# Eight 16-row DMAs in place of one 128-row DMA for each main load

### What is the reference?

```python
mask = (x > 0).astype(emb_w.dtype)
ev = mask @ emb_w
rowsq = jnp.sum(emb_w * emb_w, axis=1)
sum_sq = mask @ rowsq
second = 0.5 * (jnp.sum(ev * ev, axis=-1) - sum_sq)
linear = g_bias + mask @ bias_w
return linear + second[:, None]
```

### What was edited?

Each of the eight main loads is issued as eight DMAs of 16 consecutive partitions (rows 0 to 15, 16 to 31, and so on), all on the same queue and with the same semaphore, and VectorE waits for eight times the count. The bytes, the slots and the smaller loads behind are the same.

```diff
+ROWS_AT_ONCE = 16
...
             for c in range(CHUNKS):
                 if c >= SLOTS:
                     sp.wait_ge(s_mask, pieces_to[c - SLOTS])
-                sp.dma_start(slot[c % SLOTS], in_dram(first_tile[c], CHUNK)).then_inc(s_ring[c % SLOTS], 16)
+                for r0 in range(0, P, ROWS_AT_ONCE):
+                    rows = slice(r0, r0 + ROWS_AT_ONCE)
+                    sp.dma_start(slot[c % SLOTS][rows, :],
+                                 in_dram(first_tile[c], CHUNK)[rows, :]).then_inc(s_ring[c % SLOTS], 16)
...
-                        dve.wait_ge(s_ring[s], (r + 1) * 16)
+                        dve.wait_ge(s_ring[s], (r + 1) * (16 * P // ROWS_AT_ONCE))
```

### What did one profiled run look like?

How to read it: one execution, slowest core, us unless ns; L and a number is a source line. 1 busy time by engine, 2 the same in 40 slices (tenths; PEclk the granted TensorE clock), 3 DMA queues, 4 the chain that set the end, 5 groups by cost and what they waited for, 6 DMA issues and landing times.

```text
span 199.2 us, 3221 instructions
## 1 busy us (share of the span) xinstructions
PE 68.9 (35%) x1264; PEld 58.1 (29%) x1264; DVE 110.6 (56%) x96; ACT 1.7 (1%) x3; POOL 0.2 (0%) x4
## 2 busy tenths in 40 slices
PE   0000136303720571057006700760175017527374
PEld 0000025203620451046005500650164016426263
DVE  0699769207910990098019702960395049458696
ACT  2000000000000000000000000000000000000000
POOL 0000000000000000000000000000000000000000
DMA  6999999999999999999999999999999999989992
GB/s 220 477 421 421 447 461 447 447 474 434 447 421 421 421 421 421 421 421 421 421 421 474 447 447 447 474 434 434 421 421 421 421 403 403 484 382 447 392 398 69
DMA packets 2593, 83.31 MB, mean 418 GB/s; under 512 B 416, under 2 KB 672, under 8 KB 928
## 3 DMA queue, kind: packets, MB, share of 16 engines
q1 hardware_dynamic: 2592, 83.30, 97.2%
HBM read 83.30 MB, written 0.00 MB: 418 GB/s over the span
## 4 chain that ended last, share of the span: by engine, by line
DMA 76%; DVE 11%; PE 6%; issue 3%; DVEq 2%; SPq 1%
DMA x_ring<-x_all 76%; DVE masks L127 11%; PE acc L199 6%; DVEq L127 1%; DVEq L149 1%; SPq L107 0%; DVEq L146 0%; SPq L98 0%; DVE sums L177 0%; SPq L94 0%; DVE y L185 0%; DVE sums L182 0%
## 5 line engine op out<-in xcount | busy, mean ns | idle before, releaser
L127 DVE TENSOR_SCALAR masks<-x_ring 128x2048 bf16 (+1 forms) x78 | 91.4, 1216 | 80.0 <-DMA x_ring<-x_all 78.7
L199 PE MATMUL acc<-weights,masks 128*128 (+1 forms) x1240 | 67.6, 222 | 103.9 <-DVE masks L127 103.9
L199 PEld LDWEIGHTS acc<-weights,masks 128*128 128x128 bf16 x1240 | 57.1, 120 | 114.3 <-issue 114.0
L210 PE MATMUL acc<-weights,ones 1*128 1x51 bf16 x8 | 0.5, 217 | 23.9 <-DVE weights L141 23.9
L210 PEld LDWEIGHTS acc<-weights,ones 1*128 1x128 bf16 x8 | 0.4, 112 | 23.9 <-DVE weights L141 23.9
L132 DVE TENSOR_TENSOR left<-raw 128x2528 f32<-128x2528 f32 x1 | 2.8, 2794 | 5.8 <-DMA raw<-w_all 5.8
L138 DVE TENSOR_TENSOR left<-raw,weights 128x1343 f32<-128x1343 f32 x2 | 3.1, 1558 | 0.1
L137 DVE CAST weights<-raw 128x1343 bf16<-128x1343 f32 x2 | 3.1, 1554 | 0.1
L141 DVE TENSOR_TENSOR weights<-left,weights 128x2686 bf16<-128x2686 f32 x1 | 3.0, 2957 | 0.0
L133 DVE TENSOR_REDUCE emb_sq<-left 128x158 f32<-128x2528 f32 x1 | 2.8, 2786 | 0.0
L193 ACT ACTIVATE sums<-sums 128x64 f32<-128x64 f32 x1 | 0.3, 256 | 194.5 <-DVE sums L177 194.5
(11 more groups left out here) (7 smaller groups left out, 1.0 us busy)
## 6 DMA issues: line engine op xcount, KB each, us to landing
x_ring<-x_all SPq DMA_DIRECT2D x1, 6272.0 KB, 24.2
x_ring<-x_all SPq DMA_DIRECT2D x1, 4096.0 KB, 14.6
x_ring<-x_all SPq DMA_DIRECT2D x1, 2048.0 KB, 19.1
raw<-w_all SPq DMA_DIRECT2D x1, 1343.0 KB, 6.0
x_ring<-x_all SPq DMA_DIRECT2D x1, 1024.0 KB, 21.1
x_ring<-x_all SPq DMA_DIRECT2D x1, 512.0 KB, 21.9
x_ring<-x_all SPq DMA_DIRECT2D x1, 256.0 KB, 22.1
x_ring<-x_all SPq DMA_DIRECT2D x1, 192.0 KB, 22.0
```

Source lines behind the costliest of these rows:

```text
L127: return nc.vector.tensor_scalar(masks[m][:, cols], x, 0.0, None, ALU.is_gt)
L199: last = nc.tensor.matmul(acc[:, j, 0:PARTS * COLS], mask[:, j * P:(j + 1) * P], w, start=False, stop=stop)
L210: nc.tensor.matmul(acc[:, j, 0:PARTS * COLS], ones[:, :], weights[0:1, TILES + 1, :, :].rearrange("p k c -> p (k c)"), start=True, stop=Fa ...
```

### How fast was the old version?

| | |
|---|---|
| time, median of 3 | 200.6 us |
| the profiled execution, its own time | 200.51 us |
| its span | 199.2 us |
| busy: DVE / PE / PEld / ACT | 110.6 / 68.9 / 58.1 / 1.7 us |
| DMA read from HBM | 83.30 MB, 418 GB/s over the span |
| chain that ended last | DMA 76%, DVE 11%, PE 6% |

### What did the forecast say?

The prediction took the DMA engines to bound the kernel; eight chunks at 1.6 times 19.35 us add 93 us, 200.6 + 93 = 293 us, range 215 to 450 us.

### What happened to the run time?

The edit cost 221.1% of the run time.

The changed kernel takes 643.7 us (median of four executions, 643.31 to 647.47) where the kernel before takes 200.61 us: 3.211 times as long, 95% interval 3.198 to 3.224. The profiled execution has a span of 646.0 us.

What follows compares the result with a forecast made beforehand.

Steps and rivals of the forecast that it cites:

- The bound: In the main loads: the DMA engines bound the kernel, packets filling 97.2% of their span, a chunk taking 19.35 us at 434 GB/s.
- The cost of the added issues: In issuing each chunk: seven more issues of about 0.33 us, 2.3 us, hidden because a chunk is issued 9.4 us early.
- The shared way: In the main loads' writes: sixteen neighbouring partitions share a way into the memory, so engines wait for each other; no separate size.
- an engine that gets a little ahead finds the next rows free: In the main loads: engines drift apart, no further than two slots allow, so the loss from waiting is only partial.
- the factor of 1.6: On each chunk's load time of 19.35 us: a judgement that no row sizes, 93 us more; bounds 1.1 and 2.6.
- The rival that happened: In the main loads: engines never drift apart, four to a way, a chunk takes 77 us, 665 us total; chance one in ten.
- The way to the other side: In the main loads: each engine is held by its own 27 GB/s, not where it writes; time stays 200.6 us; no-difference chance 0.08.

### Why was the prediction wrong?

**Main cause.** The eight DMAs of a chunk make all sixteen DMA engines write the same sixteen neighbouring partitions of SBUF, the core's memory, at once. These have four ways into it, so four engines share each, and a row of 64 KB takes 9.365 us on an engine in place of 2.418 us. Eight rows make 74.9 us a chunk in place of 19.35 us; eight times the difference is about 445 us, and 443 us were measured. What isolates it is the place written: with the same eight DMAs, the same row sizes and the same rows of DRAM, but each DMA writing partitions 8 apart (two engines to a way), the kernel took 370.4 us.

**The bound: right.** It was said that the DMA engines bound the kernel, a chunk taking 19.35 us at 434 GB/s. After the change they bound it still: they have a packet in hand for 99.4% of the span, at 113 GB/s over the main loads, and VectorE waits 523.0 us for them, where it waited 78.7 us.

**The cost of the added issues: right.** The seven issues more per chunk were taken as hidden behind the loads. With eight DMAs per chunk that each write all 128 partitions, the kernel took 205.1 us, 4.5 us over the kernel before, smaller packets included.

**The shared way: right, but too narrow.** The prediction expected that neighbouring partitions share a way and that engines wait for each other there. Reading rows from other places of DRAM but writing the same sixteen partitions left the kernel at 639.7 us, so it is the writing. "Neighbouring" was too narrow: with two DMAs of 64 rows per chunk, each over half of the partitions, the kernel took 370.3 us, as it did with 16 rows that lie 8 apart. A map in which partitions 32 apart are on the same way explains both.

**The step that failed: "an engine that gets a little ahead finds the next rows free, so they should drift apart ...; the loss is then partial".** From it came the factor of 1.6 and 293 us. The factor was 3.87. The engines did not drift: in the packet records after, they start their second row within 3.4 us of each other and their last row, some 580 us later, within 3.5 us. Nor is it that leads were only too small. Three small loads of 4 KB rows ahead of the first chunk made three engines about one, two and three rows late, so that they wrote other partitions than the rest. They and all others still took 9.25 us a row, and the engines had a packet in hand throughout (DMA share 0.99 to 1.01). The small rows were held back as well: one engine that still wrote them between partitions 51 and 101, while thirteen wrote 32 to 47, took 0.62 to 0.64 us for 4 KB, where such a row takes 0.16 us in the kernel before. An engine that has got ahead, or writes elsewhere, gains nothing.

The same is seen in the changed kernel where the loads change form. The first smaller load writes 128 rows of 49 KB at once; a row takes 1.85 us in the kernel before. After the change eight engines begin it while the other eight are still on their last row of the last chunk (start us: duration us, in order of start; packets of that load alone):

```
603.7:5.06 603.8:4.95 603.9:4.89 604.0:4.86 604.1:4.78 604.3:4.58 604.5:4.48 604.5:4.48
605.8:3.85 606.2:3.19 606.4:3.08 606.7:2.82 606.8:2.80 606.8:2.79 606.8:2.75 607.1:2.67
608.8:1.85 608.8:1.85 608.8:1.85 608.8:1.85 608.8:1.85 608.9:1.85 608.9:1.86 608.9:1.85
```

All eight early engines take 4.5 to 5.1 us, though the late ones crowd only four ways, and a load in which sixteen engines take 1.85 us a row does not have eight of them on the same four. The last crowded row ends at 607.1 us, and every row that starts from 608.8 us on takes 1.85 us again. So the crowded ways set a pace for all sixteen engines, and that is why being ahead did not pay. Through what the engines are tied together was not isolated; reads that are held up behind stalled writes and a shared path of the writes are both open. The Trainium skill, DMA: Bandwidth & Descriptors, "Back-pressure in remote DMA", says of transfers between cores that a saturated SBUF port clogs the path also for other engines that use it; no run here isolates this for loads from DRAM, though the packets above would fit it.

**The rival that happened.** The prediction gave one chance in ten to engines that never drift apart, four to a way, at 665 us. The time was 643.7 us: the four take 3.87 times as long as one, not four times. The evidence for its chance was thin on either side, as every main load of the kernel before writes all 128 partitions, so no row showed engines crowded. The way to the other side, each engine held by its own 27 GB/s wherever it writes, is refuted by the same rows: 64 KB in 9.365 us is 7.0 GB/s.

### What carries over to other kernels?

A load that is cut should be cut along the free dimension, with all 128 partitions in each DMA: eight DMAs cut by columns cost 4.5 us here, eight cut by partitions 443 us. When DMAs of fewer partitions are queued, ask which partitions all sixteen engines write at one moment, and do not count on the queue to spread them. A DMA share near 1.00 is no sign of a good rate; put the GB/s of the stretch, or the time of one packet, beside it.

### What did the runs show of the hardware that was not expected?

- Engines do not drift apart: leads of about one, two and three rows left every row at 9.25 us. Engines that write elsewhere were slowed too: one took 0.62 to 0.64 us in place of 0.16 us for a row of 4 KB, and engines that had gone on to a load of 128 rows about 5 us in place of 1.85 us for a row of 49 KB.
- Sharing is not exactly proportional: two engines to a way take 2.11 times as long (5.10 us for 64 KB), four take 3.87 times (9.365 us).
- A DMA of 64 contiguous partitions and a DMA of 16 partitions that lie 8 apart give the same 209 GB/s.
